# Counting edges by node in the second aggregation instead of in the attention

### What is the reference?

```python
edge_index = jnp.stack([src, dst])
x = x + _L0_gnn_ref(_layernorm(x, axis=-1), src, dst, edge_weight, L0_gnn_W, L0_gnn_b)
x = x + _L0_ffn_ref(_layernorm(x, axis=-1)[None], ...)[0]
x = x + _L1_gnn_ref(_layernorm(x, axis=-1), edge_index, edge_weight, 12500, L1_gnn_W, ...)
x = x + _L1_ffn_ref(_layernorm(x, axis=-1)[None], ..., L1_ffn_edge_index)[0]

def _L1_ffn_ref(x, ...):              # heads 4, experts 4
    src, dst = edge_index with one loop of each node behind it
    e = leaky_relu(a_src[src] + a_dst[dst]); ee = exp(e - segment_max(e, dst)[dst])
    alpha = ee / (segment_sum(ee, dst)[dst] + 1e-16)
    agg = segment_sum(h[src] * alpha, dst) + b_gat
    scores = _layernorm(agg, ...).mean over the heads; the best 2 of 4 experts, softmax w
    return sum over experts of g * (gelu(x @ W1 + b1) @ W2 + b2)
```

### What was edited?

The counting leaves `attention_table` and `attend`. `aggregate_edges` takes it, in its second call alone: SyncE loads the destinations in two halves, VectorE splits them into fields, each written twice side by side, and from group 8 to 178 builds one-hot rows by one compare a group; TensorE counts them one group later, into a bank of its own. The group of sums then has seven banks, and `last_i` is done at group 183 of 208. In a row of `hot` the 128 places now lie next to each other.

```diff
+class Tally:
+    COLS = 6
+    STEPS = -(-GCH // COLS)
+    FIRST = 8
+    def __init__(self, s, last_i):
+        self.last_i = last_i
+        self.goal = s.sb("goal", [P, GCH // 2], I32)
+        self.fields, self.places = s.sb("fields", [P, GCH, 2, 2], BF16), s.sb("places", [P, P], BF16)
+        self.hot = s.sb("hot", [P, 2, self.COLS, 2, P], BF16)
+        self.bench = self.hot[:, :, :, :, :].rearrange("p b c d n -> p (b c d n)")
+        self.wide = self.bench[:, 0:GCH].bitcast(I32)
+        self.counts, self.ends = (self.goal[:, at:at + TILES].bitcast(F32) for at in (0, P))
+        sums = s.ps("count_ps", [P, 512])
+        self.count_ps, self.last_ps = sums[:, 0:TILES], sums[:, P:P + TILES]
+        self.goal_in, self.halved, self.chain, self.hot_done, self.tallied, self.run, self.based = (
+            s.sem(n) for n in ("goal_in", "halved", "tally_chain", "hot_done", "tallied", "run", "based"))
+    def cols(self, n):
+        return range(n * self.COLS, min((n + 1) * self.COLS, GCH))
+def tally_load(sp, c, targets, h):
+    if h:
+        sp.wait_ge(c.halved, 1)
+    sp.dma_start(c.goal[:, :], targets[:, h * GCH // 2:(h + 1) * GCH // 2]).then_inc(c.goal_in, 16)
+def tally_fields(nc, dve, link, k, c, h):
+    at = slice(h * GCH // 2, (h + 1) * GCH // 2)
+    dve.wait_ge(c.goal_in, 16 * (h + 1))
+    if h == 0:
+        link(nc.vector.tensor_copy(c.places[:, :], k.iota[:, :]))
+    link(nc.vector.tensor_scalar(c.wide, c.goal[:, :], 7, None, ALU.logical_shift_right))
+    link(nc.vector.tensor_copy(c.fields[:, at, 0, :], bc(c.wide, 2)))
+    link(nc.vector.tensor_scalar(c.wide, c.goal[:, :], P - 1, None, ALU.bitwise_and))
+    dve.sem_inc(c.halved, 1)
+    link(nc.vector.tensor_copy(c.fields[:, at, 1, :], bc(c.wide, 2)))
+def tally_rows(nc, dve, c, n):
+    if n >= 2:
+        dve.wait_ge(c.tallied, n - 1)
+    m, at = len(c.cols(n)), c.cols(n)[0]
+    nc.vector.tensor_tensor(c.hot[:, n % 2, 0:m, :, :].rearrange("p c d (i t) -> p (c d) i t", t=2),
+                            bc(c.places[:, :].rearrange("p (i t) -> p i t", t=2), 2 * m, 1),
+                            bc(c.fields[:, at:at + m, :, :].rearrange("p c d t -> p (c d) t"), P // 2, 2), ALU.is_equal).then_inc(c.hot_done, 1)
+def tally_counts(nc, pe, c, n):
+    pe.wait_ge(c.hot_done, n + 1)
+    for col in c.cols(n):
+        h = c.hot[:, n % 2, col % c.COLS, :, :]
+        ins = nc.tensor.matmul(c.count_ps, h[:, 1, :], h[:, 0, 0:TILES], start=col == 0, stop=col == GCH - 1)
+    ins.then_inc(c.tallied, 1)
+def tally_runs(nc, dve, link, c):
+    dve.wait_ge(c.tallied, c.STEPS)
+    link(nc.vector.tensor_scalar(c.counts[:, :], c.count_ps, 1.0, None, ALU.add))
+    link(nc.vector.tensor_tensor_scan(c.ends[:, :], c.counts[:, :], c.counts[:, :], 0.0, ALU.add, ALU.bypass))
+    link(nc.vector.tensor_tensor(c.ends[:, :], c.ends[:, :], c.counts[:, :], ALU.subtract))
+    dve.sem_inc(c.run, 1)
+def tally_bases(nc, pe, k, c):
+    pe.wait_ge(c.run, 1)
+    nc.tensor.matmul(c.last_ps, k.before[:, :], c.counts[:, :], start=True, stop=False)
+    nc.tensor.matmul(c.last_ps, k.ones[:, :], c.ends[:, :], start=False, stop=True).then_inc(c.based, 1)
+def tally_ends(nc, dve, link, c):
+    dve.wait_ge(c.based, 1)
+    link(nc.vector.scalar_tensor_tensor(c.last_i[:, :], c.last_ps, 1.0, c.counts[:, :], ALU.subtract, ALU.add))
...
+def aggregate_edges(nc, k, table, q, agg, begun, w, first, last, clear, words=None, last_i=None):
...
-        NB = BANKS
+        NB = BANKS if last_i is None else BANKS - 1
+        c = None if last_i is None else Tally(s, last_i)
...
             def _(sp):
+                if c is not None:
+                    tally_load(sp, c, gdst, 0)
...
                 for j in range(CGROUPS):
...
+                    if c is not None and j == 5:
+                        tally_load(sp, c, gdst, 1)
...
+                count = Chain(dve, c.chain) if c is not None else None
                 for g in range(groups):
                     add(g)
+                    n = g - Tally.FIRST
+                    if c is not None and g in (4, 6):
+                        tally_fields(nc, dve, count, k, c, g // 2 - 2)
+                    if c is not None and 0 <= n < c.STEPS:
+                        tally_rows(nc, dve, c, n)
+                    if c is not None and n == c.STEPS + 2:
+                        tally_runs(nc, dve, count, c)
+                    if c is not None and n == c.STEPS + 4:
+                        tally_ends(nc, dve, count, c)
                     sort_on_vector(nc, dve, w, share(g), share(g + 1), sort_ps)
...
                     if p % BANKS == BANKS - 1:
                         g = p // BANKS
+                        n = g - Tally.FIRST
+                        if c is not None and 1 <= n <= c.STEPS:
+                            tally_counts(nc, pe, c, n - 1)
+                        if c is not None and n == c.STEPS + 3:
+                            tally_bases(nc, pe, k, c)
...
-def attention_table(nc, k, a, heads, table, sorted_words, words, src, dst, fields):
+def attention_table(nc, k, a, heads, table, sorted_words, words, src, dst):
...
-                dve.wait_ge(goal_in, 16)
-                link(nc.vector.tensor_scalar(wide[:, :], goal[:, :], 7, None, ALU.logical_shift_right))
-                link(nc.vector.tensor_copy(fields[:, :, 0], wide[:, :]))
-                link(nc.vector.tensor_scalar(wide[:, :], goal[:, :], P - 1, None, ALU.bitwise_and))
-                link(nc.vector.tensor_copy(fields[:, :, 1], wide[:, :]))
...
-def attend(nc, k, a, table, words, src, dst, fields, res, last_i, f_turned, ys, spare, hid):
+def attend(nc, k, a, table, words, src, dst, res, f_turned, ys, spare, hid):
...
-        hot = s.sb("hot", [P, 4, P, COLS], BF16)
...
-                def tally(g):
-                    pe.wait_ge(hot_done, g + 1)
-                    for c in cols(g):
-                        h, j = hot[:, g % 2 * 2 + c % COLS // 3, :, :], 2 * (c % 3)
-                        ins = nc.tensor.matmul(count_ps[:, 0:TILES], h[:, :, j + 1], h[:, 0:TILES, j], start=c == 0, stop=c == GCH - 1)
-                    ins.then_inc(tallied, 1)
...
                     results(m, n, h)
-                    if 1 <= m <= TALLIES:
-                        tally(m - 1)
-                pe.wait_ge(run, 1)
-                nc.tensor.matmul(last_ps, k.before[:, :], counts[:, :], start=True, stop=False)
-                nc.tensor.matmul(last_ps, k.ones[:, :], ends[:, :], start=False, stop=True).then_inc(based, 1)
...
-                link(v.tensor_copy(places[:, :, :], bc(k.iota[:, :], COLS)))
...
-                    if n < TALLIES:
-                        if n >= 2:
-                            dve.wait_ge(tallied, n - 1)
-                        for at in cols(n)[::3]:
-                            c = min(3, GCH - at)
-                            ins = v.tensor_tensor(hot[:, n % 2 * 2 + at % COLS // 3, :, 0:2 * c], places[:, :, 0:2 * c],
-                                                  bc(fields[:, at:at + c, :].rearrange("p c d -> p (c d)"), P, 1), ALU.is_equal)
-                        ins.then_inc(hot_done, 1)
                     take(n)
-                dve.wait_ge(tallied, TALLIES)
-                link(v.tensor_scalar(counts[:, :], count_ps[:, 0:TILES], 1.0, None, ALU.add))
-                link(v.tensor_tensor_scan(ends[:, :], counts[:, :], counts[:, :], 0.0, ALU.add, ALU.bypass))
-                link(v.tensor_tensor(ends[:, :], ends[:, :], counts[:, :], ALU.subtract))
-                dve.sem_inc(run, 1)
-                dve.wait_ge(based, 1)
-                link(v.scalar_tensor_tensor(last_i[:, :], last_ps, 1.0, counts[:, :], ALU.subtract, ALU.add))
```

More of the change, by code:

```diff
@@ L727, in _ @@
                     nc.scalar.activation(res[g % 2][:, j, :], out_ps[t % 2][:, 0:D], ACT.Copy).then_inc(made, 1)
-def aggregate_edges(nc, k, table, q, agg, begun, w, first, last, clear, words=None):
+class Tally:
[16 more added lines that the diff above has]
+        return range(n * self.COLS, min((n + 1) * self.COLS, GCH))
@@ L736, in aggregate_edges @@
+def tally_ends(nc, dve, link, c):
+    dve.wait_ge(c.based, 1)
+    link(nc.vector.scalar_tensor_tensor(c.last_i[:, :], c.last_ps, 1.0, c.counts[:, :], ALU.subtract, ALU.add))
+def aggregate_edges(nc, k, table, q, agg, begun, w, first, last, clear, words=None, last_i=None):
     groups = EPAIRS // BANKS
+    gdst = None if last_i is None else last_i[1]
+    last_i = None if last_i is None else last_i[0]
     SPAN = RING * BANKS
@@ L756, in _ @@
                     v = rows_out.rearrange("(c p r) w -> c p (r w)", p=P, c=rows_out.shape[0] // P).rearrange("c p (r d) -> c p r d", d=width)
-                    pieces += [v[c, :, :, :] for c in range(v.shape[0])]
+                    pieces += [v[i, :, :, :] for i in range(v.shape[0])]
                 n = len(pieces)
@@ L765, in _ @@
                 for j in range(CGROUPS):
-                    for c in range(j * BANKS, (j + 1) * BANKS):
```

(38 more changed lines are left out.)

### Where does the old version spend its time?

How to read it: one execution, slowest core, us unless ns; L and a number is a source line. 1 busy time by engine, 2 the same in 40 slices (tenths; PEclk the granted TensorE clock), 3 DMA queues, 4 the chain that set the end, 5 groups by cost and what they waited for, 6 DMA issues and landing times. The chain is left out here.

```text
span 8176.8 us, 89733 instructions
## 1 busy us (share of the span) xinstructions
PE 5609.0 (69%) x20059; PEld 4148.2 (51%) x20059; DVE 4610.6 (56%) x9158; ACT 3659.7 (45%) x9403; POOL 4954.2 (61%) x4772
## 2 busy tenths in 40 slices
PE   6555555555557999954455555555565899999967
PEld 4344444444455666633344444444455566666646
DVE  6455555555577999937544444444558344443334
ACT  3566666666632222213366666666632222222224
POOL 4777777777732222223377777777744777777741
PEclk9777777777757999977677777777785999999978
DMA  5333344333331111135333333333324322222246
GB/s 151 107 113 113 113 115 114 111 103 101 102 112 61 52 42 57 42 76 161 109 103 103 103 103 104 103 103 103 101 69 142 78 62 59 63 65 59 64 131 236
DMA packets 500791, 798.74 MB, mean 98 GB/s; under 512 B 123215, under 2 KB 365500, under 8 KB 500188
## 3 DMA queue, kind: packets, MB, share of 16 engines
q0 software_dynamic: 200736, 454.79, 21.2%
q1 hardware_dynamic: 299552, 338.23, 12.9%
HBM read 596.91 MB, written 197.30 MB: 97 GB/s over the span
## 5 line engine op out<-in xcount | busy, mean ns | idle before, releaser
L828 PE MATMUL part<-rows,spread 128*128 x6656 | 2292.8, 519 | 1751.8 <-SPq L768 1536.0
L828 PEld LDWEIGHTS part<-rows,spread 128*128 128x128 f32 x6656 | 1760.0, 271 | 2282.1 <-issue 1914.4
L807 DVE TENSOR_TENSOR agg<-agg,part 128x256 f32 x3328 | 1403.0, 422 | 1885.0 <-PE part L828 1558.9
L790 POOL DMA_INDIRECT rows<-f,row x1568 | 1568.1, 1000 | 515.3 <-issue 477.7
L790 POOL DMA_INDIRECT rows<-h,row x1568 | 1537.7, 981 | 506.4 <-issue 477.7
L847 ACT ACTIVATE spread<-iota,place 128x128 f32<-128x128 f32 x3328 | 1017.0, 388 | 1545.9 <-PE part L828 1448.2
L1743 POOL DMA_INDIRECT rows<-gat,src x1122 | 1093.9, 975 | 369.2 <-issue 338.7
L853 ACT ACTIVATE spread<-spread,weight 128x128 f32<-128x128 f32 x3328 | 1017.2, 388 | 13.7
L1808 PE MATMUL hid_ps<-agg,w 128*128 128x512 f32 (+1 forms) x1600 | 692.3, 585 | 49.5 <-DMA b<-in_L_ffn_b 49.5
L1819 PE MATMUL y_ps<-agg,hid 128*128 128x256 f32 x3136 | 708.4, 379 | 0.0
L400 POOL COPY spare<-pay 128x1024 f32<-128x1024 f32 x105 | 222.4, 2119 | 734.0 <-DVE pay L387 505.6
(11 more groups left out here) (382 smaller groups left out, 6117.0 us busy)
## 6 DMA issues: line engine op xcount, KB each, us to landing
expert_rows<-y_all SPq DMA_DIRECT2D x196, 256.0 KB, 2.2
made<-expert_rows SPq DMA_DIRECT2D x49, 1024.0 KB, 7.2
x<-x SPq DMA_DIRECT2D x42, 896.0 KB, 7.9
rows<-f,row POOLq DMA_INDIRECT x1568, 2.8
rows<-h,row POOLq DMA_INDIRECT x1568, 2.8
rows<-gat,src POOLq DMA_INDIRECT x1122, 2.4
xbuf<-zero SPq DMA_DIRECT2D x128, 128.0 KB
x<-xbuf SPq DMA_DIRECT2D x32, 512.0 KB, 4.9
```

What stands on the lines that cost most here:

```text
L790: pool.indirect_dma_start(out=rows[:, u, :], out_offset=None, in_=table, in_offset=bass.IndirectOffsetOnAxis(ap=q.row[:, c:c + 1], axis=0) ...
L807: nc.vector.tensor_tensor(sum_t, sum_t, part[:, p % NB, 0:D], ALU.add).then_inc(added, 1)
L828: nc.tensor.matmul(part[:, p % NB, 0:D], spread[:, p % (2 * BANKS), :], row_p, start=True, stop=True).then_inc(multiplied, 1)
```

### What were the times without the change?

| what | value |
|---|---|
| device time, median of 3 | 8170.69 us (8167.85 to 8171.03) |
| the profiled execution: its time, its span | 8178.54 us, 8176.8 us |
| busy over the span: PE, DVE, ACT, POOL | 69%, 56%, 45%, 61% |
| second aggregation's gathers (L790 rows<-h) x1568 | 1537.7 us busy, 506.4 us idle before them, 477.7 of it issue |
| attention's gathers (L1743) x1122 | 1093.9 us busy, 369.2 us idle before them, 338.7 of it issue |
| count matmuls (L1797) x1024 | 164.5 us busy, 6383.8 to 7691.8 us |
| one-hot compares (L1958) x342 | 175.3 us busy, 554 ns each |
| PE busy, granted clock, 6500 to 7800 us | 100%, 1.00 |
| PE busy, granted clock, 4700 to 5100 us | 59%, 0.77 |

### Did it help?

Run time went down by 0.75%.

| | before | after |
|---|---|---|
| device time, median | 8170.14 us | 8107.84 us |
| ratio to before, 95% interval | | 0.9925 [0.9907, 0.9942] |
| span of the profiled execution | 8176.8 us | 8108.3 us |
| second aggregation's 1,568 gathers, busy | 1537.7 us | 1572.3 us |
| attention's 1,122 gathers, busy | 1093.9 us | 1066.0 us |

Of the ten executions of the kernel before with its compares cut, further down, one took 8573.48 us at a granted clock of 0.732 where the others had 0.82, and its ratio leaves it out.

What follows compares the result with a forecast made beforehand. The prediction took PE to bound the attention, with GpSimd's gathers right under it, and GpSimd to pace the second aggregation. Its terms: 8170.7 - 73 (attention) + 2 (sort's turns and loads) = 8100 us, range 8078 to 8128.

Steps and rivals of the forecast that it cites:

- the second bound right under it: Attention stage: GpSimd's 1,122 row gathers, 1.280 us each when nothing holds them back, bound the stage right after PE.
- the forecast from the gathers' cost: Attention: gathers from 6341.5, 1122 x 1.280 us plus 2.5 for landing, end at 7780, when the last block begins.
- TensorE's own relief: Attention: removing 171 groups of six counting matmuls, 0.86 us each, takes 147 us off PE's path.
- the 77 us forecast: End of attention: PE through its last step near 7703, gathers ending later, at 7780.
- The attention's gain: Attention: last block of records begins at 7780 instead of 7853.04, gaining 73 us, half of PE's relief.
- The cost of a gather: Attention: one GpSimd row gather takes 320/250 = 1.280 us where nothing holds it back.
- The second aggregation, which takes the counting in: Second aggregation: goes at GpSimd's pace, absorbs the moved work; 2 us allowed for the sort's turns and two loads.
- The step that failed: Second aggregation: one 1,536-element compare, about 1.1 us, fits in VectorE's 2.80 us idle per group of eight sums.
- The forecast sum: Whole kernel: 8170.7 - 73 + 2 = 8100 us.
- the range: Whole kernel's predicted time: 8078 to 8128 us, around 8100.
- The other steps: Second aggregation: six counting matmuls fit in PE's wait; seven banks cost nothing; 2 us allowed for sort's turns and loads.
- The forecast way to slower: Second aggregation: compare at half rate, counts at half clock; 1.1 us over per group, 171 times, 8286 us; slower 0.03.

### Why was the prediction right, and where it was right by luck?

The main cause of the measured gain is that TensorE no longer does the 1,024 counting matmuls inside the attention, whose pace it set: their going made that stage 74.3 us shorter. The forecast said so and was right: TensorE first, GpSimd's row gathers as the second bound right under it, and a gain cut short when the second bound takes over. With the count matmuls gone and the old compares left in the attention, the attention took 1437.3 us from its first gather to its last block of records; the forecast from the gathers' cost had been 7780 - 6341.5 = 1438.5 us, and the kernel before took 1511.6. With the compares cut and the matmuls kept, the kernel took 8165.3 us against 8166.2: TensorE was the bound, and nothing else was to be had while it was. TensorE's own relief was put too high: 147 us, where its last expert result came 122 us sooner after the first gather (1386.7 us in place of 1508.9). That cost nothing, as the gathers ended later still, but by 22 us and not by the 77 us forecast.

Two terms of the sum were mis-sized, by the same omission and in opposite directions.

The attention's gain was put at 73 us and measured 102.6. The cost of a gather, 1.280 us, was read in a window in which VectorE still ran the one-hot compares that the change takes away. Without them a gather costs (7781.95 - 6375.30) / 1121 = 1.255 us. Putting compares of the same size back, into a tile that nobody reads, lengthened the attention by 28.3 us, 1437.3 against 1409.0.

The second aggregation, which takes the counting in, was to cost 2 us and cost 33.8 (the attention's first gather at 6375.3 us in place of 6341.5). The step that failed is that the moved compare costs nothing because it fits in the 2.80 us for which VectorE idles in each group of sums. It did fit: the compare took 0.95 us, less than the 1.1 allowed, and GpSimd's idle time before its gathers stayed at 506 us. But that stage is paced by GpSimd, and the compare does not cost VectorE's time there, it costs GpSimd's: gathers that began while it ran took 1361 ns in the mean against 945 beside nothing. With the compare cut to two elements the kernel took 8065.4 us in place of 8107.8, so the compare's price is 42 us (the 33.8 above is against an execution of the kernel before whose gathers in this stage took some 8 us more than those of the same code in another). With the compare's constant operand, the numbers 0 to 127 in fp32, read from PSUM the kernel took 8068.0 us at 1.75 us a compare, and with the same operand in SBUF, the compare just as long, 8214.1 us. So VectorE's load is innocent, and two operands in SBUF are what holds GpSimd up.

The forecast sum, -73 + 2 = -71, met -102.6 + 33.8 = -68.8 in the profiled spans (-62 by the medians) by luck: both errors are near 30 us and cancel. That the time fell in the range says little about the second half of the argument. The other steps held: the six counting matmuls of a group and both loads of destinations found room, and the sums did not miss the eighth bank (with all of these in place and the compare cut, the aggregation's gathers took 1530.0 us, against 1529.6 with none of them). The forecast way to slower, where sort and counts make VectorE and TensorE wait for each other, did not show: even the 1.75 us compare was absorbed when one of its operands lay in PSUM.

The Trainium skill, SBUF — State Buffer, section "Who interferes with whom", says that a VectorE instruction with two SBUF inputs contends with a GpSimd instruction that reads SBUF, while one with at most one SBUF input outside the two-port modes does not. This case agrees: additions with one input in PSUM left the gathers at 945 ns, and the kernels with the two compares of 1.75 us differ by 146 us.

### What carries over to other kernels?

In a stage that GpSimd paces, price work on VectorE by where its operands lie, not by VectorE's idle time: read the mean of GpSimd's instructions with and without the neighbour in the timeline. When a cost is read from a stretch that the change itself will alter, ask what else runs in that stretch and leaves with it. And where a one-hot compare has to run beside gathers, one operand in PSUM is worth more than the doubled rate of 16-bit operands: here 40 us for a compare 1.8 times as long.

### What was not expected of the hardware?

A gather that is held up takes nearly its whole time once the VectorE instruction has ended: with a compare from 5012.85 to 5014.60 us, the gather that began at 5013.33 ended at 5015.42, 0.82 us behind the compare, where a free gather takes 0.95 us in all. Of the 137 gathers that began while a compare of 0.95 us ran, 122 took longer than 960 ns, and eight in ten of these ended 0.815 to 0.821 us after it. The 117 that were under way when the compare began lost nothing (945 ns).

The price grows faster than the compare's length. At 0.95 us a compare made the aggregation's gathers (1572.3 - 1530.0) / 171 = 0.25 us longer in sum, at 1.75 us (1677.1 - 1526.2) / 171 = 0.88 us against the same compare from PSUM. A longer compare catches more gathers, 180 in place of 137, and each of these loses more, 948 ns in place of 416. Part of the first figure is netted: the compare shifts the sort's swaps away from gathers that these would have held up, and the excess beside swaps fell from 236 gathers of 1159 ns to 192 of 1109. The sort's swaps, with two fp32 operands in SBUF, have been in the stage all along and hold gathers up as well, by an estimated 236 x (1159 - 948) ns = 50 us in the kernel before; what their removal from that stage would give was not tried.
